# Dense expert layer in front of the attention, seven of eight token groups prepared inside it

### What is the reference?

```python
x = x + _L0_attn_ref(xn, ...) + _L0_ffn_ref(xn, ...)
xn = _layernorm(x, axis=-1)
x = x + _L1_attn_ref(xn, W_query, W_key, W_value) + _L1_ffn_ref(xn, Wg, bg, Wt, bt, W1, b1, W2, b2)
...
def _L1_attn_ref(x, W_query, W_key, W_value):
    q, k, v = x @ W_query, x @ W_key, x @ W_value
    attn = softmax(q @ k.T / sqrt(128), axis=1)
    return attn.T @ v
...
def _L1_ffn_ref(inputs, Wg, bg, Wt, bt, W1, b1, W2, b2):      # all 8 experts on every token
    gate = softmax(x @ Wg + bg)
    adapted = gate - sigmoid(x @ Wt + bt) * 0.125
    w = max(adapted, 0) / its sum (1 where that is 0)
    h = gelu(einsum('td,edf->etf', x, W1) + b1)
    return einsum('te,etd->td', w, einsum('etf,efd->etd', h, W2) + b2)
```

### Which lines change?

The dense layer is moved in front of the attention. Before its first unit all eight groups get their first normalisation, but only group 0 gets its sum, second normalisation, turn, split and gates. The other seven groups get theirs inside the first three groups of the dense layer, by fixed positions in the unit loops of each engine: sums and second normalisation on GpSimd, moments and factors (a Newton root of three steps) and high and low parts on VectorE, turns and logits on TensorE, in three batches of gates (group 0, groups 1 and 2, groups 3 to 7). The dense layer's weights are loaded and split inside layer 0's chunk loop (high part on ScalarE, low part on GpSimd) and no longer beside the attention's start; `ln_b` is added as a bias of an existing ScalarE copy; the inverse-transform matrix is loaded after the last spectrum product. Outputs are stored in sixteen pieces as the attention ends its rows.

```diff
-                if isinstance(q, int) and q == 1:
-                    sp.dma_start(inv[:], dft_inv).then_inc(inv_in, 16)
+                if turn == TURNS - 1:
+                    sp.wait_ge(products_done, 2 * PAIR)
+                    sp.dma_start(inv, dft_inv).then_inc(inv_in, 16)
...
-
-            all_chunks(sp, chunk_loads)
-
-            sp.wait_ge(x1_done, G)
-            for n, (src, view, col, cols) in enumerate(pieces1):
+                if turn is not None:
+                    piece_load(turn)
+
+            def piece_load(n):
+                src, view, col, cols = pieces1[n]
                 if n >= STAGES:
                     sp.wait_ge(w1_lo_done, n - STAGES + 1)
                 sp.dma_start(view(wst1[:, n % STAGES, 0:cols]), src).then_inc(wst1_in[n % STAGES], 16)
 
-            sp.wait_ge(gates1_copied, 1)
-            sp.dma_start(gates_dram.rearrange("(a t) e p -> (t e) a p", a=2), gates_t).then_inc(gates_out, 16)
-            sp.wait_ge(gates_out, 16)
-            sp.wait_ge(up1_done, 1)
+            _, half = all_chunks(sp, chunk_loads)
+
+            for n in range(TURNS, len(pieces1)):
+                piece_load(n)
...
+            for i in range(2):
+                sp.dma_start(hid1[:, i], y_rows[i * B * L:i * B * L + W].rearrange("(p b) h -> p (b h)", b=B)
+                             ).then_inc(first_y_in, 16)
...
+            for e in range(4):
+                gate1_load(0, e)
+            gate1_loads(0, batch=1)
+            gate1_loads(1)
+            gate1_loads(2, batch=2)
+            with sp.Fori(3, G - 1) as g:
+                gate1_loads(g)
+            gate1_loads(G - 1, last=True)
...
-                if isinstance(q, int) and 3 <= q < 3 + G:
-                    pool.wait_ge(group_in[q - 3], 32)
-                    nc.gpsimd.tensor_tensor(for_batch(acc[:, q - 3]), for_batch(acc[:, q - 3]), row(2), ALU.add).then_inc(acc_ready, 1)
+                if turn:
+                    weights_low(turn - 1)
+
+            def weights_low(n):
+                _, _, col, cols = pieces1[n]
+                pool.wait_ge(w1_hi_done, n + 1)
+                nc.gpsimd.tensor_tensor(w_lo[:, col:col + cols], wst1[:, n % STAGES, 0:cols],
+                                        w_hi[:, col:col + cols].bitcast(F32), ALU.subtract).then_inc(w1_lo_done, 1)
...
+            def layer0_sum(g):
+                pool.wait_ge(scaled_done, g + 1)
+                if g:
+                    pool.wait_ge(second_in[g % 4], 16 * (g // 4 + (g % 4 > 0)))
+                else:
+                    pool.wait_ge(group_in[0], 32)
+                nc.gpsimd.tensor_tensor(rows3(g), rows3(g), for_batch(acc[:, g]), ALU.add).then_inc(x1_done, 1)
+
+            def normalised1(g, batch):
+                pool.wait_ge(norm2_ready, batch + 1)
+                if g >= 2:
+                    pool.wait_ge(xt1_done, g - 1)
+                for b in range(B):
+                    t = slice(g * B + b, g * B + b + 1)
+                    last = nc.gpsimd.tensor_scalar(xn1[:, g % 2, b * P:(b + 1) * P], xn[:, g * B + b, 0:P],
+                                                   mid1[:, 0, t], mid1[:, 2, t], ALU.mult, ALU.add)
+                last.then_inc(xn1_done, 1)
+
+            for n in range(TURNS - 1, len(pieces1)):
...
+                weights_low(n)
+            scale_rows(0)
+            layer0_sum(0)
...
-            for i in range(G + 2):
-                if i < G:
-                    add_first(i)
-                if i >= 2:
-                    add_second(i - 2)
-                    scale_rows(i - 2)
-
-
-            for n, (_, _, col, cols) in enumerate(pieces1):
-                pool.wait_ge(wst1_in[n % STAGES], 16 * (n // STAGES + 1))
-                nc.gpsimd.tensor_copy(w_hi[:, col:col + cols], wst1[:, n % STAGES, 0:cols]).then_inc(w1_hi_done, 1)
-                pool.wait_ge(w1_hi_done, n + 1)
-                nc.gpsimd.tensor_tensor(w_lo[:, col:col + cols], wst1[:, n % STAGES, 0:cols],
-                                        w_hi[:, col:col + cols].bitcast(F32), ALU.subtract).then_inc(w1_lo_done, 1)
+            add_first(1)
+            add_first(2)
+            scale_rows(1)
+            add_second(1)
+            scale_rows(2)
+            add_second(2)
+            add_first(3)
+            layer0_sum(1)
+            layer0_sum(2)
+            add_second(3)
+            for g in range(3, 5):
+                scale_rows(g)
+                add_first(g + 1)
+                layer0_sum(g)
+                add_second(g + 1)
+            for g in range(1, 3):
+                normalised1(g, 1)
+            for g in range(5, G):
+                scale_rows(g)
+                if g + 1 < G:
+                    add_first(g + 1)
+                layer0_sum(g)
+                if g + 1 < G:
+                    add_second(g + 1)
+            for g in range(3, G):
+                normalised1(g, 2)
 
 
         @block.scalar
...
+                    weights_high(turn - 1)
+
+            def weights_high(n):
+                _, _, col, cols = pieces1[n]
+                act_e.wait_ge(wst1_in[n % STAGES], 16 * (n // STAGES + 1))
+                copy(w_hi[:, col:col + cols], wst1[:, n % STAGES, 0:cols]).then_inc(w1_hi_done, 1)
...
+            def gate_exp(batch):
+                t = slice(BATCHES[batch][0] * B, BATCHES[batch][1] * B)
+                act_e.wait_ge(gate_soft, batch + 1)
+                nc.scalar.activation(gl[:, t, 0:E], gl[:, t, 0:E], ACT.Exp).then_inc(gate_exp_done, 1)
+                nc.scalar.activation(gl[:, t, E:E + 1], gl[:, t, E:E + 1], ACT.Tanh, scale=0.5).then_inc(gate_exp_done, 1)
+
+            for n in range(TURNS - 1, len(pieces1)):
+                weights_high(n)
+            root(0, 0, root1_done, mid_stats)
+            for i in range(G):
+                if i + 1 < G:
+                    root(0, i + 1, root1_done, mid_stats)
+                normalised(rows3(i), for_batch(ps[:, i % 4]), 0, i, norm1_ready, norm1_done)
+                if i == AHEAD:
+                    root(1, 0, root2_done, mid_stats2)
+                    normalised(for_batch(xn1[:, 0]), rows3(0), 1, 0, norm2_ready, xn1_done)
+            act_e.wait_ge(xt1_done, 1)
+            copy(xt1_hi[:, 0], ps[:, 6]).then_inc(xt1_hi_done, 1)
+            gate_exp(0)
+
+
...
+                    nc.scalar.activation(hid1_hi[:, u % 4], ps[:, u % 4], ACT.Gelu_apprx_tanh,
+                                         bias=b1_sb[:, u:u + 1]).then_inc(hid1_done, 1)
+                    if is_at(g, u, 0, 29):
+                        gate_exp(1)
+                    if is_at(g, u, 2, 27):
+                        gate_exp(2)
+
+            for g in range(3):
+                hidden1(g)
+            with act_e.Fori(3, G) as g:
+                hidden1(g)
...
+            def first_sum():
+                dve.wait_ge(first_y_in, 32)
+                dve.wait_ge(x1_done, 1)
+                for i in range(2):
+                    v = step.mark(tt(rows3(0), rows3(0), for_batch(hid1[:, i]), add))
+                    need(v)
+                moments(rows3(0), 1, 0, mid_stats2)
+                norm_factors(1, 0, root2_done, norm2_ready)
+
+            def turned_high_low(g):
+                dve.wait_ge(xt1_done, g + 1)
+                nc.vector.tensor_copy(xt1_hi[:, g], ps[:, 6 + g % 2]).then_inc(xt1_hi_done, 1)
 
             def low1(g):
                 dve.wait_ge(xt1_hi_done, g + 1)
-                tt(xt1_lo[:, g], ps[:, 4 + g % 2], xt1_hi[:, g].bitcast(F32), sub).then_inc(xt1_lo_done, 1)
-
-            for i in range(G + LEAD + 1):
-                j, l = i - LEAD, i - LEAD - 1
-                if i < G:
-                    residual(i)
-                if 0 <= j < G:
-                    layer0_sum(j)
-                if i < G:
-                    norm_factors(0, i, root1_done, norm1_ready)
-                if 0 <= j < G:
-                    norm_factors(1, j, root2_done, norm2_ready)
-                if l >= 0:
-                    low1(l)
+                tt(xt1_lo[:, g], ps[:, 6 + g % 2], xt1_hi[:, g].bitcast(F32), sub).then_inc(xt1_lo_done, 1)
+
+            def unit_moments(g):
+
+                dve.wait_ge(x1_done, g + 1)
+                need(step.n)
+                for b in range(B):
+                    step.mark(nc.vector.bn_stats(stats[:, B + b], xn[:, g * B + b, 0:P]))
+                need(step.n)
+                for b in range(B):
+                    step.mark(nc.vector.bn_aggr(mid1_mv[:, g * B + b], stats[:, B + b]))
+
+            def unit_factors(batch):
+
+                t = slice(BATCHES[batch][0] * B, BATCHES[batch][1] * B)
+                var, r, a, c = mid1_mv[:, t, 1], mid1[:, 0, t], mid1[:, 1, t], mid1[:, 2, t]
+                need(step.n)
+                v = step.mark(ts(a, var, LN_EPS, None, add))
+                need(v)
+                v = step.mark(ts(r.bitcast(mybir.dt.int32), a.bitcast(mybir.dt.int32), -0.5, MAGIC_ROOT, mul, add))
+                need(v)
```

(273 more changed lines are left out.)

308 lines of the change are left out of this document (123 added, 185 removed).

### Where does the old version spend its time?

The page is one execution under the profiler, slowest core; times in us unless marked ns, Lnnn a source line. Parts: engine busy times, 40 slices in busy tenths (PEclk is TensorE's granted clock), DMA queues, the critical chain, the costliest instruction groups (busy, mean ns, idle before and its releaser), DMA issues.

```text
span 900.5 us, 12854 instructions
## 1 busy us (share of the span) xinstructions
PE 798.2 (89%) x4080; PEld 629.2 (70%) x4080; DVE 631.8 (70%) x1367; ACT 577.8 (64%) x1043; POOL 236.5 (26%) x296
## 2 busy tenths in 40 slices
PE   7967634998789992888999999999999999999997
PEld 6526623665456541877999997888888888888885
DVE  7699526877844668829777766777777777777676
ACT  5842102444345444626656559999999999999984
POOL 0077771377766667093000000000000000000000
PEclk9976556999999996569999999999999999999998
DMA  8534652556657348050000002211222122222222
GB/s 272 204 135 144 211 172 57 198 177 169 200 154 205 95 79 130 28 147 14 7 1 1 1 1 71 50 49 49 50 48 47 47 49 46 52 46 51 47 78 63
DMA packets 79276, 82.03 MB, mean 91 GB/s; under 512 B 10944, under 2 KB 63552, under 8 KB 78976
## 3 DMA queue, kind: packets, MB, share of 16 engines
q1 hardware_dynamic: 68224, 67.52, 26.3%
q0 software_dynamic: 6784, 13.44, 6.0%
q10 hardware_dynamic: 4224, 0.52, 0.4%
HBM read 57.76 MB, written 23.70 MB: 90 GB/s over the span
## 4 chain that ended last, share of the span: by engine, by line
PE 53%; DVE 7%; ACT 3%; issue 2%; POOL 1%; ACTq 0%; POOLq 0%; DVEq 0%
PE ps L1563 17%; PE ps L1564 16%; PE ps L1565 16%; PE ps L1798 3%; ACT xn L868 2%; POOL y_rows L648 1%; DVE stats L1381 1%; DVE sm L1430 1%; DVE mid L956 1%; DVE xn L1401 1%; DVE mid L962 0%; DVE pt_lo L1450 0%; DVE mid L958 0%; DVE mid L1392 0%; PE ps L1873 0%
## 5 line engine op out<-in xcount | busy, mean ns | idle before, releaser
L1536 DVE TENSOR_TENSOR hid_lo<-hid,hid_hi 128x512 fp32r<-128x512 f32 x256 | 176.4, 691 | 86.5 <-ACT hid_hi L935 83.9
L934 ACT ACTIVATE hid<-ps,b_sb 128x512 f32<-128x512 f32 x256 | 178.2, 696 | 21.1 <-PE ps L1565 3.3
L935 ACT ACTIVATE hid_hi<-ps,b_sb 128x512 fp32r<-128x512 f32 x256 | 176.8, 691 | 0.0
L1563 PE MATMUL ps<-hid_hi,w_lo 128*128 128x512 f32 x256 | 100.1, 391 | 1.8 <-DVE hid_lo L1536 1.8
L1563 PE MATMUL ps<-xt_hi,w_lo 128*128 (+1 forms) x256 | 100.2, 392 | 0.0
L1565 PE MATMUL ps<-xt_hi,w_hi 128*128 (+1 forms) x256 | 99.7, 389 | 0.0
L1565 PE MATMUL ps<-hid_hi,w_hi 128*128 128x512 f32 x256 | 99.7, 389 | 0.0
L1564 PE MATMUL ps<-xt_lo,w_hi 128*128 (+1 forms) x256 | 99.6, 389 | 0.0
L1564 PE MATMUL ps<-hid_lo,w_hi 128*128 128x512 f32 x256 | 99.6, 389 | 0.0
L648 POOL DMA_INDIRECT y_rows<-yo,row_of x76 | 81.5, 1072 | 67.2 <-issue 61.2
L606 POOL DMA_INDIRECT x_slots<-xn,slot x64 | 71.0, 1110 | 63.1 <-DVE expert_of L1170 43.9
(11 more groups left out here) (320 smaller groups left out, 1771.8 us busy)
## 6 DMA issues: line engine op xcount, KB each, us to landing
gate_row<-gates_dram SPq DMA_DIRECT2D x64, 256.0 KB, 4.8
wc<-w_split SPq DMA_DIRECT2D x19, 682.0 KB, 5.1
x_slots<-prod SPq DMA_DIRECT2D x11, 520.0 KB, 11.3
w_split<-wc SPq DMA_DIRECT2D x8, 682.0 KB
xc<-x_slots SPq DMA_DIRECT2D x19, 260.0 KB, 2.7
acc<-y_rows POOLq DMA_DIRECT2D x16, 256.0 KB, 6.3
acc<-w SPq DMA_DIRECT2D x16, 256.0 KB, 2.8
wd<-w SPq DMA_DIRECT2D x19, 192.0 KB, 3.7
```

The costliest lines, as they stand in the source:

```text
L934: nc.scalar.activation(hid1[:, u % 4], ps[:, u % 4], ACT.Gelu_apprx_tanh, bias=b1_sb[:, u:u + 1])
L935: nc.scalar.activation(hid1_hi[:, u % 4], ps[:, u % 4], ACT.Gelu_apprx_tanh, bias=b1_sb[:, u:u + 1]).then_inc(hid1_done, 1)
L1536: tt(hid1_lo[:, u % 4], hid1[:, u % 4], hid1_hi[:, u % 4].bitcast(F32), sub).then_inc(hid1_lo_done, 1)
L1563: mm(dst, a_lo, b_hi, start=first, stop=False)
```

### How long did it take before?

| | before |
|---|---|
| time, median of three | 900.04 us |
| the profiled execution: time, span | 902.29 us, 900.5 us |
| granted TensorE clock, mean | 0.922 |
| busy share PE, DVE, ACT, POOL | 89%, 70%, 64%, 26% |
| layer 0's chunks end, attention starts | about 320 us, 389.9 us |
| last turn of attended rows, first low part of the dense layer | 536.5 us, 542.8 us |

### Did it help?

New time over old: 1.0075, so slower.

The changed kernel takes 906.64 us (median of ten runs, 903.88 to 909.49) against 900.13 us for the kernel before: a ratio of 1.0075, 95% interval 1.0055 to 1.0096. It is slower by about 6.5 us where 877 us was forecast. The profiled execution took 908.98 us, its span is 907.1 us, the mean granted clock 0.940 (0.922 before).

What follows compares the result with a forecast made beforehand. The prediction saw the kernel alternate between a stage that TensorE and ScalarE fill and one where both starve. It summed 900.5 - 32 - 7 - 3 + 18 = about 877 us, range 863 to 893.

Steps and rivals of the forecast that it cites:

- The weight pieces lie off the path: Layer 0's chunks: the dense layer's weight pieces moved into them were taken to lie off the path, with no charge.
- First product down near 358 us: Start of the dense layer: its first down product was put near 358 us, 32 us earlier than the attention had started.
- 24 us for the eight first normalisations: Before the dense layer: the eight first normalisations were said to still take about 24 us.
- 5 for group 0: Before the dense layer: 5 us more were estimated for group 0's own sum and factors.
- 9 us for logits and gates: Before the first down product: 9 us for group 0's logits and gates, which VectorE does before the first low part.
- 18 us for what comes back in the dense layer: Dense layer: VectorE's used-up slack, stalls, GpSimd beside it and TensorE's added work were charged 18 us together.
- 10 had been estimated: Dense layer: TensorE itself was to gain transposes and logits, about 10 us in a stage that it fills.
- the lumps of the prediction: Dense layer's first three groups: about 35 us of VectorE work uses up roughly 37 us free, and lumps stall TensorE.
- GpSimd slowed VectorE as well: Dense layer: GpSimd working beside VectorE, 2.08 us for one row scaling, may slow both.
- 7 and 3 us at the attention's two ends: Attention: the 7 us fill between it and the experts goes, and its tail is about 3 us shorter than the dense layer's.
- strongest way to the other side: Dense layer and chunks: VectorE falls behind, TensorE waits, loads lengthen chunks; 50 us given back, near 908 us; slower: 0.08.

### Why was the prediction wrong?

**The cause.** The new order does win time: 24.6 us between layer 0 and the next large stage, 12.1 us in the attention and at the end. It gives back 43.3 us in three places, and for each a run was made without it. Preparation of seven groups inside the dense layer costs 26 us in the profiled executions, some 20 us by the medians: with it left out, the dense layer took 359.2 in place of 385.2 us. Working out the low parts of the dense layer's weights on GpSimd inside layer 0's chunks costs 19 us: with them on VectorE the inverse transform's products started 19.3 us earlier and the kernel took 886.7 us, 1.3% below the kernel before. The removal of eight additions from GpSimd gave back 10 us of these. The offset of 32 bytes between the operands of the dense products costs 9 us: with it taken away by two unused columns the dense layer took 376.2 us and the kernel 900.8 us. No run took away two of these at once.

**"The weight pieces lie off the path."** This step of the prediction is wrong, and it was enough to turn the sign: with the low parts off GpSimd the change is a gain. The prediction gives no reason for it. GpSimd was busy for 48.4 of the 75 us from 245 to 320 us in the kernel before, which looks like room. But its idle time while it does layer 0's chunks is almost all "issue" before its own scatters, 38.6 us from 180 to 322 us of the changed kernel, and only 2.0 us is behind ScalarE (35.9 and 3.5 us in the kernel before); ScalarE in turn waited 55.8 us for GpSimd's gates.

```profile
POOL y_rows L682 <- issue: 38.6, 63, 2.1
...
POOL y_rows L682 <- ACT yo L906: 2.0, 1, 2.0
```

So GpSimd sets the pace of the chunks. The first inverse product moved from 314.1 to 322.5 us, about the difference of thirteen subtractions (17.0 us) and eight additions (10.3 us), and to 303.2 us when the subtractions went to VectorE. GpSimd was busy for 1.08 us with each scatter, four in a chunk. The Trainium skill, "GPSIMD Engine Reference", section "When to use GPSIMD", says that GpSimd itself generates the descriptors of a DMA issued through it; the time it is busy with each scatter fits that.

**"First product down near 358 us."** It came at 373.7 us, 16 us after the forecast's own sum. Of these, 10.9 us are the longer chunks: ScalarE turned to the first normalisations at 330.4 in place of 319.5 us. Another 5 us come from a misreading. The sum took 24 us for the eight first normalisations from a chain of waits that shows one at 341.3 us, and called it the last. It was the sixth; in the kernel before the eighth ended at 354.3 us, 34.8 us after the start (ScalarE, start and duration):

```profile
319.51 1.28 ACT L863 ACT_TABLE_LOAD   x1
...
341.26 1.51 ACT L868 ACTIVATE xn<-ps,mid 128x128 f32<-128x128 f32 x4 [4.66 <-DVE mid L1392]
...
348.19 1.51 ACT L868 ACTIVATE xn<-ps,mid 128x128 f32<-128x128 f32 x4 [5.24 <-DVE mid L1392]
...
352.83 1.51 ACT L868 ACTIVATE xn<-ps,mid 128x128 f32<-128x128 f32 x4 [0.75 <-DVE mid L1392]
```

After the change the eight and group 0's second normalisation, which stands between them, took 34.2 us, where the sum had 24 us for the eight and 5 for group 0. The last term, 9 us for logits and gates, was right: 9.2 us from 364.5 to 373.7 us.

**"18 us for what comes back in the dense layer."** The mechanism was right, the term too small: 26 us in the profiled executions. TensorE's own added work is about 13 us where 10 had been estimated (84 logit products 0.11 us apart and 28 turns). That it counts at full length is shown: with 56 of the logit products, 6.3 us, left out the three groups fell by 7.8 us. The rest is read from the trace and was not taken apart by runs. TensorE waits 8.5 us behind VectorE, against 1.0 us without the preparation. The three longest waits, 2.8, 2.0 and 1.8 us, each stand behind an unbroken row of small VectorE operations, a batch's gates or factors, which are the lumps of the prediction. Behind two of them the granted clock fell to 0.50 for 3.4 us; the dense products ran 0.43 us apart there in place of 0.23, by estimate 1.6 us lost each time. GpSimd slowed VectorE as well, as the prediction suspected; the last section has the lines. In the order before, this work stood where TensorE was busy for 28.1 of 45 us; the move put it where TensorE has no time to spare.

**Not in the sum: the pace of a dense product.** The sum kept the dense layer's own length as it was, without a reason. After the change a unit takes 1.40 in place of 1.36 us, 256 times 0.04 us, with the same instructions at a full granted clock. Moving the weights by 32 bytes, or moving tokens, hidden parts and weights so that all start on a multiple of 64, each brought 1.36 us back; shifting all regions of the kernel before by 32 bytes changed nothing (898.4 us). So in these products it is the offset between the moving operand and the weights, not the alignment of either. What in the chip makes it so no run here shows.

**"7 and 3 us at the attention's two ends."** 12.1 us were measured for 10 forecast.

Added up: 16 us at the first product down, 8 us in the preparation and 9 us in the pace, less 2 us at the attention's ends, are the 31 us between the forecast's sum, 876.5 us, and the span of 907.1 us. The range ended at 893 us. The prediction's strongest way to the other side came to 908 us through a slower VectorE and chunks that lengthen under the added loads, and had 8 chances in 100. That its number is near the measured one is in part luck: the chunks lengthened by GpSimd's subtractions, not by the loads, and the pace of the products was not in it.

### To carry to other kernels

An engine whose gaps are only the issue of its own next DMA, as GpSimd's here, has no room, whatever its busy share says; before work is moved to it, look at what ends its idle time. Before a length is read from a chain of waits, count its repetitions: this one left the normalisation at 341.3 us with two of eight still to come. TensorE work moved out of a stage that starves into one that TensorE fills is paid there at full length, so only what other engines can do in their slack is free. After a change of the buffers, compare the pace of one unchanged unit before and after: a layout can take 3% of a stage without any wait in the trace.

### What did the hardware show that was not expected?

A product of 128x512 in fp32r, fed one after another, took 0.2267 us (1.36 / 6) when its moving operand and its weights started at the same offset from a multiple of 64 bytes, and 0.2333 us (1.40 / 6) when they started 32 bytes apart. The difference is 16 columns at 2.4 GHz (0.0067 x 2400), that is 64 bytes of fp32. Both operands on a multiple of 64 (two kernels) and both 32 bytes past (two kernels) are fast, and every profiled kernel with moving operand past and weights on one (four) is slow. The Trainium skill, "TensorE: Matmul & The Clock Gate", section "Step-by-step: what each phase is for", says that the next weights' load does not take read bandwidth from the running product; the runs show that the pace depends on where the two operands lie, and do not show whether the load is what slows the product. One thing limits the finding: in the attention's scores the weights are the tokens, and there the products start 0.231 to 0.233 us apart (medians) in the kernel before, with both operands on a multiple of 64, and 0.231 to 0.235 us in the changed kernel, with the tokens 32 bytes past and the moving operand on one. So the offset is not the only thing that sets the pace, and the other way round it cost next to nothing here.

In the trace GpSimd holds VectorE up for the length of an instruction. One VectorE operation of the first normalisations, alone and beside a GpSimd sum, and that sum (three rows of the changed kernel's timelines, start and duration):

```profile
348.55 0.17 DVE L1041 TENSOR_SCALAR mid<-mid 128x4 f32<-128x4 f32 x1
...
351.21 1.18 DVE L1041 TENSOR_SCALAR mid<-mid 128x4 f32<-128x4 f32 x1
...
351.18 1.18 POOL L732 TENSOR_TENSOR xn<-xn,acc 128x512 f32<-128x512 f32 x1 [0.22 <-DMA acc<-y_rows]
```

Both end at 352.4 us. From 330 to 374 us eight such operations of 0.16 to 0.17 us took 0.55 to 2.53 us, 9.3 us too long together, and each ended within 0.04 us of a GpSimd sum or product. In the first three groups of the dense layer six operations of 0.7 us beside such GpSimd work were together 6.6 us too long. Not every VectorE operation is held up: statistics from 334.67 us on and a reciprocal at 335.89 us kept their usual lengths beside GpSimd's subtraction. No run took GpSimd's sums away from beside VectorE alone, so how much of the two stretches hangs on this is open.
